# Attention products over three heads instead of two, and the expert sums of a group in one PSUM bank

## What was changed

The keys of a head now take 42 rows, of which 37 are real, so that a transpose turns three heads (126 columns) and six transposes cover 18 places, 16 of them heads. The second product of attention has 126 rows and 51 columns (the last one 42 and 17), six per image for eight. The values are copied in three parts per image: the first by SyncE, the other two by DMAs that GpSimd issues. The sums of a group of experts lie side by side in one bank, which a product of zeros with `start=True` opens; all products after it accumulate. Layer 0 makes queries and keys in three batches for two, layer 1 in two for three. The banks are handed out anew, and the order of calls changes on every engine.

```diff
-HP = HEADS // 2
-HC = HP // DC
+TRIO = 3
+KT = 42
+TALL = TRIO * KT
+HT = -(-HEADS // TRIO)
+HC = HT // 2
-BATCHES = (((0, 1), (2,)), ((0,), (1,), (2,)))
+BATCHES = (((0,), (1,), (2,)), ((0, 1), (2,)))
-SCORES, OUT, SUM = (0, 1), 2, ((3, 4), (0, 1))
+SCORES, OUT, SUM = (0, 1), 2, (3, 4)
...
 def send_values(L, t):
                 for i in range(IN_TILE[t]):
-                    for g in range(2):
-                        sp.dma_start(vbd[UPPER * g:UPPER * g + SENT, IMAGE0[t] + i, :, :, :],
-                                     vrow[S * i:S * i + SENT, t, g, :, :, :]).then_inc(in_v[t], 16)
+                    sp.dma_start(vbd[KT * 0:KT * (0 + 1), IMAGE0[t] + i, 0:SENT[0]],
+                                 vrow[S * i:S * i + KT, t, 0, 0:SENT[0]]).then_inc(in_v[t], 16)
...
+            def send_lower(L, t, j):
+                pool.wait_ge(v_sb, TRIO * (TILES * L + t + 1))
...
+                for i in range(IN_TILE[t]):
+                    pool.dma_start(vbd[KT * j:KT * (j + 1), IMAGE0[t] + i, 0:SENT[j]],
+                                   vrow[S * i:S * i + KT, t, j, 0:SENT[j]]).then_inc(in_lower[t], 16)
...
 GpSimd's order:
             residual_bias(2)
+            send_lower(0, 0, 1)
+            send_lower(0, 0, 2)
+            send_lower(0, 1, 1)
+            send_lower(0, 1, 2)
+            send_lower(0, 2, 1)
+            send_lower(0, 2, 2)
             residual_rstd(0)
             residual_rstd(1)
+            send_lower(1, 0, 1)
+            send_lower(1, 0, 2)
             residual_rstd(2)
+            send_lower(1, 1, 1)
             residual_tokens()
+            send_lower(1, 1, 2)
+            send_lower(1, 2, 1)
+            send_lower(1, 2, 2)
             last_rstd(0)
...
 def turn_probs(L, p, h):
                 for k in range(HC):
-                    two = prob[:, p, 2 * (HC * h + k):2 * (HC * h + k) + 2, :].rearrange("p s w -> p (s w)")[:, 0:BOTH]
-                    last = pe.transpose(bank(b)[0:BOTH, P * k:P * k + BOTH], two, ident[0:BOTH, 0:BOTH])
+                    three = prob[:, p, TRIO * (HC * h + k):TRIO * (HC * h + k + 1), :].rearrange("p s w -> p (s w)")
+                    last = pe.transpose(bank(b)[0:TALL, P * k:P * k + BOTH], three, ident[0:BOTH, 0:BOTH])
...
 def attend(L, p):
-                for k in range(HP):
+                for k in range(HT):
+                    n = min(TRIO, HEADS - TRIO * k)
+                    cols = slice(TRIO * VW * k, TRIO * VW * k + VW * n)
                     for i in range(2):
-                        last = pe.matmul(bank(OUT)[UPPER * i:UPPER * i + S, 2 * VW * k:2 * VW * (k + 1)], pT[:, p, k, S * i:S * (i + 1)],
-                                         vbd[0:BOTH, 2 * p + i, k, :, :], start=True, stop=True)
+                        last = pe.matmul(bank(OUT)[UPPER * i:UPPER * i + S, cols], pT[0:KT * n, p, k, S * i:S * (i + 1)],
+                                         vbd[0:KT * n, 2 * p + i, cols], start=True, stop=True)
...
+            def clear(k):
+                take(SUM[k], y_sb, GROUPS[k][-1] + 1)
+                pe.matmul(bank(SUM[k])[:, 0:DC * (n1 - n0)], nought[:, 0:P], nought[:, 0:DC * (n1 - n0)], start=True, stop=True)
...
 def experts(k, e):
                 for c in range(DC):
+                    to = bank(SUM[k])[:, c * (n1 - n0):(c + 1) * (n1 - n0)]
                     for i in range(DC):
-                        last = pe.matmul(bank(SUM[k][c])[:, 0:n1 - n0], we[:, i, e * D + c * P:e * D + (c + 1) * P], xw[:, e, i, n0:n1],
-                                         start=(e == 0 and i == 0), stop=(e == E - 1 and i == DC - 1))
-                    last.then_inc(ex_ps, 1)
+                        last = pe.matmul(to, we[:, i, e * D + c * P:e * D + (c + 1) * P], xw[:, e, i, n0:n1],
+                                         start=False, stop=True, skip_group_check=True)
+                last.then_inc(ex_ps, 1)
...
 VectorE's order, where layer 1 begins:
             top_two(0)
+            residual(2)
+            combine(0)
+            residual_stats(2)
+            logits(1)
+            normed(2)
+            top_two(1)
+            combine(1)
             spread_keys(1, 0)
-            combine(0)
-            residual(2)
-            logits(1)
-            residual_stats(2)
-            top_two(1)
-            normed(2)
-            combine(1)
-            less_max(1, 0)
...
 def sum_out(t): one sum for both halves of the last tile, where there was one for each half
```

More of the change, by code:

```diff
@@ L43 @@
 BOTH = UPPER + S
-GAP0 = 32
-SENT = 48
 RG = 2
 HG = UPPER // HD
-HP = HEADS // 2
-HC = HP // DC
+HH = HEADS // RG
+TRIO = 3
[3 more added lines that the diff above has]
+HC = HT // 2
+OF_PLACE = tuple(len(range(j, HEADS, TRIO)) for j in range(TRIO))
+FROM_PLACE = tuple(sum(OF_PLACE[:j]) * HD for j in range(TRIO))
 KW = HG * S
@@ L77 @@
 EMBED = (0, 3, 1)
[L78 to L86, removed]
+OUTPUTS = ((5, 6, 4, 7), (4, 7, 6, 7))
+TURNED = ((6, 4, 5), (3, 3, 4))
+QUERIES = ((7, 4, 5), (5, 5))
+KEYS = ((5, 7, 6), (3, 4))
+VALUES = ((6, 3, 7), (5, 6, 6))
+PROBS = (((3, 4), (3, 6), (7, 4), (5, 7)), ((5, 6), (7, 5), (6, 7), (5, 6)))
+PROJECT = (3, 6, 4)
+WEIGHTS = (7, 7, 7)
+BACK = (5, 5, 6)
 def vit_layer(nc, a):
@@ L134, in vit_layer @@
         kz = sb("kz", [P, DC, HG, NTOK])
-        vrow = sb("vrow", [P, TILES, 2, HP, 2, VW])
-        vbd = sb("vbd", [UPPER + SENT, B, HP, 2, VW])
+        vrow = sb("vrow", [P, TILES, TRIO, WIDE])
+        vbd = sb("vbd", [TALL, B, WIDE])
         mx = sb("mx", [BOTH, PAIRS, HEADS])
-        prob = sb("prob", [BOTH, PAIRS, HEADS, UPPER])
-        pT = sb("pT", [BOTH, PAIRS, HP, PT])
+        prob = sb("prob", [BOTH, PAIRS, TRIO * HT, KT])
+        pT = sb("pT", [TALL, PAIRS, HT, PT])
         rec = sb("rec", [BOTH, PAIRS, HEADS])
@@ L159, in vit_layer @@
         comb = sb("comb", [FULL, TILES, P])
+        nought = sb("nought", [P, DC * max(n1 - n0 for n0, n1 in COLS)], F32R)
         combT = sb("combT", [P, NTOK])
@@ L175, in vit_layer @@
         in_v = [sem(f"in_v{t}") for t in range(TILES)]
+        in_lower = [sem(f"in_lower{t}") for t in range(TILES)]
         in_cb = [[sem(f"in_cb{k}_{e}") for e in range(E)] for k in range(len(GROUPS))]
         in_wp = [sem(f"in_wp{k}") for k in range(3)]
-        idle_made, gaps_made, gains_made, mvx_zero, half_made, probs_zero, y_zero, iota_made = map(
-            sem, ("idle_made", "gaps_made", "gains_made", "mvx_zero", "half_made", "probs_zero", "y_zero",
+        idle_made, gaps_made, gains_made, mvx_zero, half_made, probs_zero, y_zero, nought_made, iota_made = map(
+            sem, ("idle_made", "gaps_made", "gains_made", "mvx_zero", "half_made", "probs_zero", "y_zero", "nought_made",
                   "iota_made"))
-        values_zero, gap_zero, ones_made = map(sem, ("values_zero", "gap_zero", "ones_made"))
+        values_zero, ones_made = map(sem, ("values_zero", "ones_made"))
         pix_ps, pixd_sb, pixa_sb, stat_made, mean_made, ve_made, dev_made, st_ps, st_sb, emb_ps, sums_sb, u_ps = map(
@@ L199, in vit_layer, with parts @@
             sem, ("y_ps", "stat4_made", "mv4_made", "rstd4_made", "yn_made"))
+        def parts(rows_of_values):
+            return rows_of_values[:, :, 0:HT * TRIO * VW].rearrange("p t (k s v) -> p t k s v", s=TRIO, v=VW)
         def batch(L, b):
@@ L372, in _ @@
             make_table()
+            deviation(2)
             embed_rstd(0)
-            deviation(2)
             residual_bias(0)
@@ L432, in values_out @@
                     act.wait_ge(lg_made, t + 1)
-                    act.wait_ge(in_v[t], 16 * 2 * IN_TILE[t])
+                    act.wait_ge(in_v[t], 16 * IN_TILE[t])
+                    act.wait_ge(in_lower[t], 16 * 2 * IN_TILE[t])
                 if L == 0 and t == 0:
                     act.wait_ge(values_zero, 1)
-                for g in range(2):
-                    act.activation(vrow[0:m, t, g, :, g, 0:HD], bank(VALUES[L][t])[0:m, P * g:P * (g + 1)].rearrange("p (k v) -> p k v", v=HD),
+                for j in range(TRIO):
+                    n = OF_PLACE[j]
+                    act.activation(parts(vrow[0:m, t:t + 1, j, :])[:, 0, 0:n, j, 0:HD],
+                                   bank(VALUES[L][t])[0:m, FROM_PLACE[j]:FROM_PLACE[j] + HD * n].rearrange("p (k v) -> p k v", v=HD),
                                    ACT.Copy).then_inc(v_sb, 1)
@@ L491, in _ @@
             exps(0, 0)
-            values_out(0, 2)
             queries_out(0, 1)
             probs_out(0, 0, 0)
+            queries_out(0, 2)
+            values_out(0, 2)
+            probs_out(0, 0, 1)
             exps(0, 1)
-            probs_out(0, 0, 1)
             probs_out(0, 1, 0)
+            exps(0, 2)
             probs_out(0, 1, 1)
-            exps(0, 2)
+            outputs_out(0)
             probs_out(0, 2, 0)
-            outputs_out(0)
             probs_out(0, 2, 1)
@@ L508, in _ @@
             tokens_out(1, 0)
+            outputs_out(3)
             values_out(1, 0)
-            outputs_out(3)
```

(164 more changed lines are left out.)

51 lines of the change are left out of this document (31 added, 20 removed).

## What the kernel has to compute

```python
# x: 64 images of 3x96x96; 36 patches of 16x16 and one class token: 37 rows of 256
z = layernorm(layernorm(patches) @ W_proj + b_proj); h = concat(cls, z) + pos_emb
# layer 0: 16 heads of 16
out = softmax(q k^T / 4) v                       # per image and head, 37 x 37
h = layernorm(h + out @ Wo.T + bo)
# layer 1: the same attention without output product, and a mixture of 8 experts
gate = softmax(h @ W_gate + b_gate); top_g, top_i = top_k(gate, 2)
moe = einsum('bsef,bse->bsf', einsum('bsd,edf->bsef', h, W_experts) + b_experts, combine)
y = layernorm(h + attn_out + moe)
```

## Where the time went without the edit

| | before |
|---|---|
| time, median of 3 (lowest to highest) | 92.27 us (92.25 to 92.35) |
| time of the profiled execution | 92.28 us |
| its span, slowest core (all cores) | 90.7 us (88.4 to 90.7) |
| TensorE busy, matmul / weight load | 79.8 us / 65.8 us |
| VectorE / ScalarE / GpSimd busy | 57.3 / 26.4 / 16.8 us |
| mean granted TensorE clock of that core | 0.975 |

### One profiled run, no edit

The page is one execution under the profiler, slowest core; times in us unless marked ns, Lnnn a source line. Parts: engine busy times, 40 slices in busy tenths (PEclk is TensorE's granted clock), DMA queues, the critical chain, the costliest instruction groups (busy, mean ns, idle before and its releaser), DMA issues.

```text
span 90.7 us, 2528 instructions; the slowest of 8 cores (88.4 to 90.7 us)
## 1 busy us (share of the span) xinstructions
PE 79.8 (88%) x806; PEld 65.8 (73%) x806; DVE 57.3 (63%) x148; ACT 26.4 (29%) x81; POOL 16.8 (19%) x37
## 2 busy tenths in 40 slices
PE   2969989999989897988999959899999999999900
PEld 2546658686966776577698839699899899999700
DVE  3872449644749767671377789889598492532670
ACT  0520053103153564653044454701250132100000
POOL 5933065643500000020020205000000000200040
PEclk9999999999999999997599999999999999999997
DMA  0989999999622221000002123552333100010003
GB/s 5 254 182 272 253 280 336 349 335 296 248 86 77 84 81 45 0 0 7 0 0 69 30 76 100 141 143 78 89 77 77 49 7 0 0 43 0 4 0 101
DMA packets 7007, 9.70 MB, mean 107 GB/s; under 512 B 2193, under 2 KB 5682, under 8 KB 6866
## 3 DMA queue, kind: packets, MB, share of 16 engines
q1 hardware_dynamic: 6848, 9.45, 36.5%
q10 hardware_dynamic: 146, 0.08, 0.4%
HBM read 6.34 MB, written 0.31 MB: 73 GB/s over the span
## 4 chain that ended last, share of the span: by engine, by line
PE 69%; DVE 13%; issue 9%; ACT 2%; POOL 1%; POOLq 1%; DVEq 1%; ACTq 0%
PE ps L707 20%; PE ps L582 11%; PE ps L669 5%; PE ps L613 5%; PE ps L657 5%; PE ps L645 5%; PE ps L551 4%; PE ps L688 3%; PE ps L631 3%; DVE mx L919 3%; PE ps L592 2%; DVE kz L907 2%; DVE prob L921 2%; PE ps L678 2%; PE ps L601 1%
## 5 line engine op out<-in xcount | busy, mean ns | idle before, releaser
L707 PE MATMUL ps<-xw,we 128*128 128x185 f32 (+1 forms) x128 | 19.1, 300 | 0.0
L707 PEld LDWEIGHTS ps<-xw,we 128*128 128x128 f32 x128 | 17.5, 191 | 0.1
L355 POOL TENSOR_TENSOR rstd<-mv,half 111x1 f32<-111x1 f32 (+1 forms) x6 | 3.3, 550 | 56.3 <-DVE mv L1029 30.3
L582 PE MATMUL ps<-wp,xT 128*111 128x256 f32 (+1 forms) x36 | 10.6, 453 | 0.8 <-DVE xT L860 0.8
L582 PEld LDWEIGHTS ps<-wp,xT 128*111 128x111 f32 (+1 forms) x36 | 7.2, 210 | 3.1 <-issue 1.0
L450 ACT ACTIVATE pT<-ps 101x296 f32<-101x296 f32 x16 | 6.5, 418 | 9.1 <-PE ps L657 9.1
L919 DVE TENSOR_REDUCE mx<-ps 101x16 f32<-101x592 f32 x8 | 6.2, 772 | 4.6 <-PE ps L645 4.6
L657 PE MATMUL ps<-cst,prob 101*101 101x101 f32 x64 | 7.8, 256 | 0.1
L443 ACT ACTIVATE prob<-prob 101x592 f32<-101x592 f32 x8 | 5.7, 712 | 7.3 <-DVE prob L921 7.3
L657 PEld LDWEIGHTS ps<-cst,prob 101*101 101x101 f32 x64 | 6.8, 168 | 1.0 <-issue 0.9
L996 DVE TENSOR_TENSOR xw<-tT,cb 128x370 f32<-128x370 f32 (+1 forms) x16 | 6.9, 463 | 0.7 <-DMA cb<-combT 0.7
(11 more groups left out here) (91 smaller groups left out, 105.7 us busy)
## 6 DMA issues: line engine op xcount, KB each, us to landing
we<-in_we SPq DMA_DIRECT2D x1, 2048.0 KB, 18.4
vbd<-vrow SPq DMA_DIRECT2D x32, 51.0 KB, 2.0
wb<-in_wb SPq DMA_DIRECT2D x1, 776.0 KB, 12.9
wp<-in_wp SPq DMA_DIRECT2D x3, 256.0 KB, 5.4
wa<-in_wa SPq DMA_DIRECT2D x1, 768.0 KB, 11.1
cb<-combT SPq DMA_DIRECT2D x8, 92.5 KB, 2.2
xr<-in_xr SPq DMA_DIRECT2D x2, 336.0 KB, 7.9
cb<-combT SPq DMA_DIRECT2D x8, 55.5 KB, 2.0
```

Source lines behind the costliest of these rows:

```text
L582: last = pe.matmul(bank(b)[0:XW[t], 0:D], xT[t][:, f, :], wp[:, f, :], start=(f == 0), stop=(f == FC - 1))
L707: last = pe.matmul(bank(SUM[k][c])[:, 0:n1 - n0], we[:, i, e * D + c * P:e * D + (c + 1) * P], xw[:, e, i, n0:n1], start=(e == 0 and i == ...
```

## Measured

New time over old: 1.0134, so slower.

The changed kernel takes 93.44 us (median of 22 runs) against 92.32 us of the kernel before in the same runs: ratio 1.0134, 95% interval 1.0082 to 1.0186, so it is slower by about 1.2 us.

What follows compares the result with a forecast made beforehand. The prediction took TensorE to bound the kernel from about 57 us on, with short idle stretches and a reduced clock before. It summed 92.3 - 0.5 (net on TensorE) - 0.8 (new order) = 91.0 us, range 89.4 to 93.3.

Steps and rivals of the forecast that it cites:

- The last joint sum costs about 0.2 us: At the last tile's joint sum of experts: a cost of about 0.2 us, counted in the net on TensorE.
- 0.8 us from earlier expert work: Between 40 and 56 us: gates of the first two tiles finish before keys are spread, expert work fills gaps, 0.8 us gained.
- TensorE's own balance: Over TensorE's transposes, attention products, zero products and last joint sum: a net of about -0.5 us.
- Transposes: On TensorE: the load sets the pace, 48 three-head transposes at about 115 ns cost 5.5 us against 5.7, gaining 0.2.
- The second attention product: On TensorE: 24 instructions a pair for 32, a gain of 1.4 us at best over eight pairs, perhaps 1.0.
- The zero products: On TensorE, opening the banks of the expert sums: the two together cost about 0.3 us.
- The way to be slower that I named: GpSimd issues 32 value transfers; at 1 us each they delay attention and norms by 2 us or so, ending at 93.3 us.

## Afterwards

### Why the prediction was wrong

I predicted 91.0 us, 1.3 us faster; the kernel became 1.2 us slower, 93.44 us, and left the range at its upper end. The main cause of the slowdown is the end of the kernel. With the last group's sums back in two banks and added by halves, the kernel ran at 1.0041 of the time before, where the whole change ran at 1.0134, and the stretch from the last expert product to the last normalisation went back from 3.80 us to 3.04 us.

Between forecast and measurement lie 2.5 us. The forecast has the last product 1.5 us earlier than before (0.7 us of work saved, which with the last sum's 0.2 us gives the 0.5 us of the forecast, and 0.8 us of gaps filled), and it came 0.24 us later: 1.7 us. The end behind it cost 0.76 us for 0.2 us: 0.6 us. The rest of the span behind the last normalisation became about 0.2 us longer, for which there was no term.

- **"The last joint sum costs about 0.2 us" is the step that failed and that turned the sign.** It measured 0.76 us, and all of it lies behind the last product, where no other TensorE work overlaps it. I had priced the addition alone (0.40 us for 0.18 us). With two banks VectorE adds the first half while TensorE still computes the second, and TensorE turns the last tile back while VectorE takes the statistics of the tile before it; with one bank the addition, the hand-over and two transposes all stand in the chain. The kernel before with only this joint sum had 3.43 us there against 3.04 us and ran at 1.0063. The other 0.40 us is a gap in VectorE's stream between two waits: putting the wait on the products last made it vanish, and the kernel went to 1.0063; the same pair of waits in the kernel before shows 0.05 us. Its cause is open; my sum had no term for it.
- **"0.8 us from earlier expert work" is the other step that failed, and the larger miss of the forecast.** Idle time between 40 and 56 us rose from 1.71 to 3.36 us, because the joint batch of tiles 0 and 1 left TensorE without work in two gaps of 0.9 and 0.7 us. This is read from the traces. It ate what the rest saved, so that the last product ended at 85.58 us, 0.24 us later than before. Making three batches again cost more than the gap (ratio 1.0271), so how much a better filling could return was not shown.
- **Two halves in one bank are what takes away the sum by halves**, and I did not link the two. The Trainium skill, PSUM — Partial Sum Buffer, in its section on PSUM bank collisions, says that two engines may not touch the same bank and 32-partition quadrant at once, whatever the addresses. By that rule VectorE cannot read one half while TensorE writes the other. No run here shows a collision.
- **TensorE's own balance had the right sign, by errors that partly cancel.** The terms that I gave (0.2 and 1.0 us saved, 0.3 and 0.2 us lost) add up to -0.7 us and not to the -0.5 us that I wrote; without the last sum, which is VectorE's, they are -0.9 us. Read from the chain, TensorE's items give -1.5 + 0.5 + 0.5 = -0.5 us, and its busy time fell from 79.8 to 79.1 us. Transposes: I took the width loaded as the pace and expected 115 ns; with 126 columns loaded they took 87 ns, with 101 loaded 89 ns, both with 101 columns streamed. That saves 1.5 us instead of 0.2. The second attention product: I expected 1.0 us less; per instruction it went from 22 to 32 ns, as 1.5 times as many columns stream through, so it costs 0.5 us more. The zero products were 0.30 us in the chain for the second group and 0.18 us for the first, 0.5 us together for the 0.3 us that I gave both.
- The Trainium skill, TensorE: Matmul & The Clock Gate, in its section on LDWEIGHTS, estimates a weight load at the loaded columns divided by 1.2 in ns, which makes 84 ns for 101 and 105 ns for 126. The 89 ns of the narrow transpose are near it; the 87 ns of the wide one are below it, and the measurement decides: here it is not the load that sets the pace.
- **The way to be slower that I named did not happen.** The fear was that GpSimd would need 1 us to issue a transfer and so hold up attention and the norms by 2 us. It needed 0.52 us for a transfer, 16.5 us for all 32, and TensorE waited for none of them; the inverse roots between the layers started when their variance was there (their releaser is VectorE, 10.6 us of waiting in three). So 93.3 us was nearly the right time for the wrong reason, and by luck: 2 us on top of 91.0 us are 93.0 us.

What stays open: with the end restored and one zero product gone the kernel is still 0.4% (0.2 to 0.6%) slower. It is not the stretch between last product and last normalisation (3.04 us in both). About 0.25 us, most of the 0.4%, stand behind it: from the last normalisation to the end of the span every core of the kernels with the change needs 2.40 to 2.64 us, and every core of the kernel before and of the kernel before with the joint sum 2.16 to 2.32 us. What part of the change makes it was not tested; the transfers issued by GpSimd are one thing that only the kernels with the longer stretch have. The extra falls of the clock near 48 us are made by the two gaps, as filling them with useless products brought the share of cores with a fall from about 0.55 to 0.3; but removing them gave no measured time (ratio 1.0150 for the change with the gaps filled, 1.0019 with two banks as well, both intervals wide).

### What to carry to other kernels

Price the last links of a kernel apart from its average: half a microsecond of work saved in the middle was worth nothing here, as gaps elsewhere ate it, while a sum that could no longer be made by halves put its transposes into the chain. When a change packs several results into one PSUM bank, ask which reader could start on the first while the second was being written. And when operands are packed more densely, compare what streams and not the count of instructions: 24 products of 51 columns took no less time than 32 of 34, and 48 transposes of 101 columns took three quarters of 64.

### What the runs showed that I had not expected

- A gap of 0.40 us between two waits of VectorE that depends on what stands around them: 0.40 us in the changed kernel and in the one with its gaps filled, 0.05 us for the same pair in the kernel before with a joint sum and in the changed kernel with three batches in layer 1.
- Filling two gaps of TensorE of 0.9 and 0.7 us with useless products brought the share of cores whose clock fell from 57% to 31%, and the time did not follow: in 42 of 43 runs of the kernel before some core fell anyway, and the slowest core sets the time.
- Between the last normalisation and the end of the span every core of every kernel with the change needed about 0.25 us more (2.50 against 2.25 us on average), though the output and its two transfers are the same.
- A fall to half the clock (0.50 of full speed, 1.2 of 2.4 GHz) near 42 us delayed the last product by 1.4 us: 85.6 us on core 3 of the changed kernel, 84.2 us on core 2 without a fall, with the same start of the first scores at 23.98 us.
